# CIN tower on one core: pair products in place, 117-row transfers with fields outermost, another order in the first group

### What is the reference?

```python
e = jnp.stack([tbl_f[ids[:, f]] for f in range(39)], axis=1)      # (512, 39, 16)
x0 = xk = e
for W in [f0, f1, f2]:            # (39*39, 128), (128*39, 128), (128*39, 128)
    z = jnp.einsum('bfd,bgd->bfgd', x0, xk).reshape(b, f * g, d)
    cur = jnp.einsum('bpd,pm->bmd', z, W)
    outs.append(cur)
    xk = cur
z = jnp.sum(jnp.concatenate(outs, axis=1), axis=-1)               # (512, 384)
h = jnp.concatenate([z, dense_ctx], axis=1)
h = jnp.maximum(h @ W_top1 + b_top1, 0.0)
h = jnp.maximum(h @ W_top2 + b_top2, 0.0)
y = h @ W_top3
```

### What was edited?

- The pair products are written over the shifted rows (`rows[:, 2 + c]`) in place of two separate buffers; a shifted load then waits for the first-layer matmul that read the slot, not for the pair product.
- The fields and each shifted chunk come by one DMA of 117 rows with fields outermost and the three shifts inside, not by three of 39 rows; the filter's rows are put in the same order on the host. The last chunk has 117 rows too (two shifts and one more that meets zero rows of the filter), so the scratch tensor grows from 59 to 63 rows.
- The transposes take all 117 rows (117 columns of `et` a tile), and `copy_e` takes every third column.
- The next group's first-layer matmuls stand at other banks, the last of them at (tile 2, bank 8) in place of (3, 2), and the transposes at (0, 2) in place of (0, 4). `copy_hi` stands at the start of tile 3 and `split_lo` behind its first bank.
- In the first group these stand at places of their own. GpSimd gathers groups 0 and 1 and half of group 2 ahead of the first pair products, not all of the first three groups, and later gathers two groups ahead, not three. The memsets of `e_block` go to VectorE, the split of `w1` is in four parts, and TensorE runs 16 matmuls on the identity after the first gather.
- SyncE issues group i + 2's write ahead of its loads in the same pass.

```diff
--- before.py
+++ after.py
@@ -22,7 +22,6 @@
 GB = GT * TB
 ROW = GT * P
 SHIFTS = (F + 1) // 2
-EXT = F + SHIFTS
 JC = 3
 KC = JC * F
 NC1 = -(-SHIFTS // JC)
@@ -38,6 +37,9 @@
 LQ = -(-F // LK)
 LREM = F - (LQ - 1) * LK
 LOOKED = 3
+EARLY = 5
+TURN = -(-(NC1 * JC) // LK)
+EXT = F + TURN * LK
 
 ACT_BANKS = (1, 2, 4, 5, 7, 8)
 DVE_BANKS = tuple(b for b in range(NB) if b not in ACT_BANKS)
@@ -51,14 +53,20 @@
 NDENSE = 16
 
 
-LAYER1_AT = {(0, 6): 0, (1, 1): 1, (1, 6): 2, (2, 0): 3, (2, 4): 4, (2, 8): 5, (3, 2): 6}
-E_TURN_AT = (0, 4)
+
+LAYER1_AT = {(0, 4): 0, (0, 9): 1, (1, 3): 2, (1, 7): 3, (2, 1): 4, (2, 4): 5, (2, 8): 6}
+E_TURN_AT = (0, 2)
+FIRST_LAYER1_AT = {(1, 6): 0, (1, 9): 1, (2, 2): 2, (2, 5): 3, (2, 8): 4, (3, 0): 5, (3, 2): 6}
+FIRST_E_TURN_AT = (1, 0)
 GRAM_LAG = 2
 GRAM_AFTER = 0
 GRAM_COPY = 1
 
 SPLIT_FIELDS = 8
-W1_PARTS = [slice(0, 20 * M), slice(20 * M, F * M)]
+W1_HALVES = [slice(0, 20 * M), slice(20 * M, F * M)]
+W1_PARTS = [slice(0, 12 * M), slice(12 * M, 20 * M), slice(20 * M, 32 * M), slice(32 * M, F * M)]
+W1_PART_AT = {0: 0, 3: 1, 5: 2, 8: 3}
+WARM = 16
 W2_CHUNKS = [slice(f * M, min(F, f + SPLIT_FIELDS) * M) for f in range(0, F, SPLIT_FIELDS)]
 
 
@@ -71,10 +79,6 @@
 
 def dve_products_through(b):
     return sum(len(fields(x)) for x in DVE_BANKS if x <= b)
-
-
-def chunk_shifts(c):
-    return min(JC, SHIFTS - c * JC)
 
 
 def cin_tower(nc, ids, bases, table, w0a, w0b, f1, f2, dense_t, w_top1, b_top1, w_top2, b_top2,
@@ -203,27 +207,25 @@
                 eng.wait_ge(pairs_made, (group - 1) * NC1 + c + 1)
 
         def make_pairs(eng, product, group, c, made):
-            m = group * NC1 + c
             if c == 0:
-                eng.wait_ge(a_in[group % 2], 16 * JC * (group // 2 + 1))
-            eng.wait_ge(b_in[c], 16 * chunk_shifts(c) * (group + 1))
-            wait(eng, layer1_chunks, m - 1)
-            k = chunk_shifts(c) * F
-            product(rows[0:k, 2 + NC1 + m % 2, :], rows[0:k, group % 2, :], rows[0:k, 2 + c, :],
+                eng.wait_ge(a_in[group % 2], 16 * (group // 2 + 1))
+            eng.wait_ge(b_in[c], 16 * (group + 1))
+            product(rows[0:KC, 2 + c, :], rows[0:KC, group % 2, :], rows[0:KC, 2 + c, :],
                     ALU.mult).then_inc(made, 1)
 
         @block.sync
         def _(sp):
             sp.dma_start(raw_ids[:, :, :], ids).then_inc(ids_in, 16)
             sp.dma_start(base[:, :], bases).then_inc(ids_in, 16)
-            for h, cols in enumerate(W1_PARTS):
+            for h, cols in enumerate(W1_HALVES):
                 sp.dma_start(w1_raw[:, cols], f1[:, cols]).then_inc(w1_in[h], 16)
 
             def write_rows(group):
+
                 r = group % LOOKED
                 sp.wait_ge(gathered[r], 16 * LQ * (group // LOOKED + 1))
                 at = scratch.offset + group * EXT * ROW
-                full, turn = LQ - 1, SHIFTS // LK
+                full, turn = LQ - 1, TURN
                 sp.dma_start(bass.AP(scratch.tensor, at, [[D, P], [LK * ROW, full], [1, D]]),
                              looked[:, r, 0:full, :]).then_inc(written[r], 16)
                 sp.dma_start(bass.AP(scratch.tensor, at + full * LK * ROW, [[D, LREM * GB], [1, D]]),
@@ -237,24 +239,22 @@
                 if group >= 2:
                     wait_pairs(sp, group - 2, NC1 - 1)
                     sp.wait_ge(e_turned, group - 1)
-                for j in range(JC):
-                    sp.dma_start(rows[j * F:(j + 1) * F, group % 2, :],
-                                 scratch[group, 0:F, :]).then_inc(a_in[group % 2], 16)
+                at = scratch.offset + group * EXT * ROW
+                sp.dma_start(rows[0:KC, group % 2, :],
+                             bass.AP(scratch.tensor, at, [[ROW, F], [0, JC], [1, ROW]])).then_inc(a_in[group % 2], 16)
 
             def load_shifted(group, c):
-                if group >= 1:
-                    wait_pairs(sp, group - 1, c)
-                for j in range(chunk_shifts(c)):
-                    k = c * JC + j
-                    sp.dma_start(rows[j * F:(j + 1) * F, 2 + c, :],
-                                 scratch[group, k:k + F, :]).then_inc(b_in[c], 16)
+                wait(sp, layer1_chunks, (group - 1) * NC1 + c + 1)
+                at = scratch.offset + (group * EXT + c * JC) * ROW
+                sp.dma_start(rows[0:KC, 2 + c, :],
+                             bass.AP(scratch.tensor, at, [[ROW, F], [ROW, JC], [1, ROW]])).then_inc(b_in[c], 16)
 
             def load_block(group):
                 sp.wait_ge(e_tile_made, group + 1)
                 if group >= 2:
                     sp.wait_ge(gram_done, (group - 1) * GT)
                 else:
-                    sp.wait_ge(block_zero, group + 1)
+                    sp.wait_ge(block_zero, 2)
                 for b in range(TB):
                     at = slice(b * D, (b + 1) * D)
                     sp.dma_start(e_block[at, group % 2, :, b, 0:F],
@@ -264,25 +264,21 @@
             load_fields(0)
             for c in range(NC1):
                 load_shifted(0, c)
+            load_block(0)
             write_rows(1)
             load_fields(1)
-            load_shifted(1, 0)
-            load_shifted(1, 1)
-            load_block(0)
-            for c in range(2, NC1):
+            for c in range(NC1):
                 load_shifted(1, c)
-            write_rows(2)
             for i in range(NG - 1):
                 if i + 2 < NG:
+                    write_rows(i + 2)
                     load_fields(i + 2)
-                    for c in range(4):
+                    for c in range(2):
                         load_shifted(i + 2, c)
                 load_block(i + 1)
                 if i + 2 < NG:
-                    for c in range(4, NC1):
+                    for c in range(2, NC1):
                         load_shifted(i + 2, c)
-                if i + 3 < NG:
-                    write_rows(i + 3)
             sp.wait_ge(layer1_chunks, NG * NC1)
             sp.wait_ge(e_turned, NG)
             sp.dma_start(w2, f2).then_inc(w2_in, 16)
@@ -297,10 +293,12 @@
         @block.gpsimd
         def _(pool):
             pool.wait_ge(ids_in, 32)
-            nc.gpsimd.tensor_tensor(idx[:, :, :], raw_ids[:, :, :],
-                                    base[:, :].unsqueeze(1).to_broadcast([P, NG, LQ]),
-                                    ALU.add).then_inc(idx_made, 1)
-            pool.wait_ge(idx_made, 1)
+
+            def make_indices(groups):
+                n = groups.stop - groups.start
+                nc.gpsimd.tensor_tensor(idx[:, groups, :], raw_ids[:, groups, :],
+                                        base[:, :].unsqueeze(1).to_broadcast([P, n, LQ]),
+                                        ALU.add).then_inc(idx_made, 1)
 
             def gather(group, q):
                 r = group % LOOKED
@@ -312,20 +310,26 @@
                     in_offset=bass.IndirectOffsetOnAxis(ap=idx[0:n, group, q:q + 1], axis=0),
                 ).then_inc(gathered[r], 16)
 
-            for group in range(LOOKED):
-                for q in range(LQ):
-                    gather(group, q)
-                if group == 0:
-                    for r in range(2):
-                        nc.gpsimd.memset(e_block[:, r, :, :, :], 0.0).then_inc(block_zero, 1)
-
+            make_indices(slice(0, 1))
+            pool.wait_ge(idx_made, 1)
+            for q in range(LQ):
+                gather(0, q)
+            make_indices(slice(1, NG))
+            pool.wait_ge(idx_made, 2)
+            for q in range(LQ):
+                gather(1, q)
+            for q in range(EARLY):
+                gather(2, q)
             for i in range(NG - 1):
-                ahead = list(range(LQ)) if i + LOOKED < NG else []
+                ahead = list(range(LQ)) if 0 < i < NG - 2 else []
                 for c in range(NC1):
                     make_pairs(pool, nc.gpsimd.tensor_tensor, i + 1, c, pairs_made)
-                    for q in ahead[:2 - c % 2]:
-                        gather(i + LOOKED, q)
-                    ahead = ahead[2 - c % 2:]
+                    for q in ahead[:2]:
+                        gather(i + 2, q)
+                    ahead = ahead[2:]
+                if i == 0:
+                    for q in range(EARLY, LQ):
+                        gather(2, q)
 
             for c, cols in enumerate(W2_CHUNKS):
                 pool.wait_ge(w2_hi_made, c + 1)
@@ -338,7 +342,7 @@
             act.dma_start(ws[0:KC, :], w0a.rearrange("p c m -> p (c m)")).then_inc(w0_in, 16)
             act.dma_start(ws_b, w0b.rearrange("p c m -> p (c m)")).then_inc(w0_in, 16)
             for h, cols in enumerate(W1_PARTS):
-                act.wait_ge(w1_in[h], 16)
+                act.wait_ge(w1_in[h // 2], 16)
                 nc.scalar.copy(w1_hi[:, cols], w1_raw[:, cols]).then_inc(w1_hi_made, 1)
             act.dma_start(wt1[:, :, :], w_top1[0:3 * M, :].rearrange("(c p) n -> p c n", p=P)).then_inc(weights_in, 16)
```

(59 more changed lines are left out.)

### What did one profiled run look like?

How to read it: one execution, slowest core, us unless ns; L and a number is a source line. 1 busy time by engine, 2 the same in 40 slices (tenths; PEclk the granted TensorE clock), 3 DMA queues, 4 the chain that set the end, 5 groups by cost and what they waited for, 6 DMA issues and landing times.

```text
span 683.2 us, 9554 instructions
## 1 busy us (share of the span) xinstructions
PE 632.8 (93%) x2505; PEld 460.2 (67%) x2505; DVE 563.6 (82%) x1177; ACT 517.2 (76%) x1687; POOL 310.6 (45%) x277
## 2 busy tenths in 40 slices
PE   0459999999999999999999999999999999999998
PEld 0127777777777777777777777777777777775583
DVE  0536888989898989888888989898989888899790
ACT  3036888878787888887888878787888887897693
POOL 5878446373636363646446373636361313001500
PEclk9999999999999999999999999999999999999999
DMA  7425413131212222222313131222222200401000
GB/s 255 122 59 146 98 35 91 32 82 35 65 55 60 57 69 51 66 61 51 75 35 91 32 74 43 59 59 65 53 69 49 62 11 5 152 2 32 0 1 0
DMA packets 68075, 42.01 MB, mean 61 GB/s; under 512 B 49563, under 2 KB 52635, under 8 KB 67638
## 3 DMA queue, kind: packets, MB, share of 16 engines
q1 hardware_dynamic: 61666, 38.43, 20.8%
q0 software_dynamic: 5120, 1.29, 2.0%
q10 hardware_dynamic: 1236, 1.70, 0.8%
HBM read 38.16 MB, written 1.94 MB: 59 GB/s over the span
## 4 chain that ended last, share of the span: by engine, by line
PE 75%; DVE 15%; issue 2%; POOL 2%; ACT 1%; DMA 0%; DVEq 0%
PE l L553 18%; PE l L554 16%; PE l L555 16%; PE l L511 13%; DVE cur L451 7%; DVE acc L479 5%; PE gm L520 5%; DVE cur_lo L437 2%; POOL looked L310 1%; PE gm L589 1%; PE l L567 1%; PE gm L587 1%; PE gm L586 1%; DVE cur_lo L492 1%; PE et L501 1%
## 5 line engine op out<-in xcount | busy, mean ns | idle before, releaser
L384 ACT ACTIVATE prod<-l,e_tile 128x128 f32<-128x128 f32 x1536 | 458.0, 507 | 113.1 <-PE l L555 94.0
L553 PE MATMUL l<-w_lo,cur_hi 128*128 128x512 f32 (+1 forms) x640 | 304.9, 476 | 12.2 <-DVE cur_lo L437 10.6
L479 DVE SCALAR_TENSOR_TENSOR acc<-l,e_tile,acc 128x128 f32<-128x128 f32 x704 | 203.6, 342 | 63.4 <-PE l L555 58.7
L212 POOL TENSOR_TENSOR rows<-rows 117x512 f32<-117x512 f32 (+1 forms) x105 | 136.2, 1297 | 244.2 <-PE l L511 243.9
L554 PE MATMUL l<-w_hi,cur_lo 128*128 128x512 f32 (+1 forms) x640 | 247.2, 386 | 0.0
L555 PE MATMUL l<-w_hi,cur_hi 128*128 128x512 f32 (+1 forms) x640 | 246.8, 386 | 0.0
L451 DVE TENSOR_REDUCE cur<-prod 128x64 f32<-128x1664 f32 x128 | 239.9, 1875 | 0.1
L310 POOL DMA_INDIRECT looked<-table,idx x160 | 159.1, 994 | 36.2 <-issue 28.8
L553 PEld LDWEIGHTS l<-w_lo,cur_hi 128*128 128x128 f32 x640 | 120.4, 188 | 67.1 <-issue 17.0
L554 PEld LDWEIGHTS l<-w_hi,cur_lo 128*128 128x128 f32 x640 | 120.7, 189 | 45.5 <-issue 25.5
L555 PEld LDWEIGHTS l<-w_hi,cur_hi 128*128 128x128 f32 x640 | 120.3, 188 | 24.4
(11 more groups left out here) (43 smaller groups left out, 179.9 us busy)
## 6 DMA issues: line engine op xcount, KB each, us to landing
rows<-scratch SPq DMA_DIRECT2D x368, 78.0 KB
looked<-table,idx POOLq DMA_INDIRECT x160, 2.6
rows<-f SPq DMA_DIRECT2D x1, 2496.0 KB, 9.5
e_block<-e_tile SPq DMA_DIRECT2D x128, 9.8 KB
gram<-f SPq DMA_DIRECT2D x1, 1280.0 KB, 8.3
gram<-f SPq DMA_DIRECT2D x1, 1216.0 KB, 11.1
scratch<-looked SPq DMA_DIRECT2D x16, 72.0 KB, 2.3
wt<-w_top ACTq DMA_DIRECT2D x1, 768.0 KB, 4.5
```

Source lines behind the costliest of these rows:

```text
L212: product(rows[0:k, 2 + NC1 + m % 2, :], rows[0:k, group % 2, :], rows[0:k, 2 + c, :], ALU.mult).then_inc(made, 1)
L384: last = nc.scalar.activation(prod[:, par, :, r * FB + j], l2[k % RING][:, j * M:(j + 1) * M], ACT.Copy, scale=e_tile[:, i % 2, q, f:f + 1])
L479: nc.vector.scalar_tensor_tensor(total, part, scale, acc[:, a, :], ALU.mult, ALU.add).then_inc(dve_products, 1)
L553: nc.tensor.matmul(out, hi, w1_lo[:, cols], start=True, stop=False)
```

### How long did it take before?

| | us |
|---|---|
| median of 3 runs | 686.84 (685.72 to 686.87) |
| the profiled execution: its time, its span | 685.15, 683.2 |
| busy PE (TensorE), DVE (VectorE), ACT (ScalarE), POOL (GpSimd) | 632.8, 563.6, 517.2, 310.6 |
| PE waits for the first rows from scratch (line 501) | 28.7 in 2 waits, longest 26.0 |
| PE waits for DVE's `cur_lo` (L553 after L437) | 10.6 in 15 waits, longest 0.7 |
| PE waits for POOL's pair products (L511 after L212) | 4.1 in one wait |
| POOL: indirect gathers (L310), pair products (L212) | 159.1 (x160), 136.2 (x105) |

### What did the forecast say?

TensorE's order was taken to bound the kernel; the terms -12.3 + 3.9 - 4 - 5.8 = -18.2 us gave 668.5 us. No range was given for the total; the slower case was 690 us.

### What happened to the run time?

Faster: a run takes 2.3% less time than it did.

The changed kernel takes 670.05 us, median of four runs (669.6 to 671.65), against 686.86 for the kernel before: a ratio of 0.9766 with a 95% interval of 0.9744 to 0.9788. The medians are 16.8 us apart; by the ratio it is 16.1 us.

What follows compares the result with a forecast made beforehand.

Steps and rivals of the forecast that it cites:

- The first group: Group 1's first products and first-layer matmuls: TensorE's 4.1 us wait and the slow stretch behind it go, 5.8 us less.
- the credit to GpSimd: First group: GpSimd reaches group 1's products before TensorE wants them, so the 4.1 us wait and slow stretch go, 5.8 us.
- The wait at each group's start: TensorE's wait for VectorE's low half at group starts: gone at 14 of 15 boundaries, 0.88 us each, 12.3 us less.
- its way to end slower: Tile 3 of every group: TensorE runs out of free banks, waits 1 us or more; with slower transposes, late products, 690 us.
- The transposes: Four transposes a group move 117 columns, not 39: 0.26 us more a group, 3.9 us added, bounds 2 and 8.
- The head: Group 0's seven first-layer matmuls, 9.45 us against 6.0 at later pace: busy TensorE and fewer transfers give about 4 us less.

### Why was the prediction right in its total and wrong in its terms?

The forecast was 668.5 us; 670.05 was measured, 16.8 us less than before where 18.2 were forecast. Direction and size held, but all four terms of the sum were off. That their errors cancelled was luck.

**The main cause.** The largest single part of the gain lies in the first group, and comes from where TensorE's program places the next group's transposes and first-layer matmuls. From the first second-layer matmul to group 1's first `gm` matmul (the product of `cur2` with the fields) the kernel before took 44.83 us and the changed one 36.15. With the later places put alone into the kernel before, that stretch took 37.09 us and the kernel 680.2 us beside 686.9. In the kernel before, TensorE, which runs its program in order, came to the transposes 2.7 us before their rows and to the first pair product 4.1 us before it was made, and the matmuls of the next stretch ran at half rate. These are its rows:

```profile
45.23 0.45 PE L501 MATMUL et<-const_sb,rows 39*128 39x39 f32 x4 [2.73 <-DMA rows<-scratch]
...
51.32 2.07 PE L511 MATMUL l<-rows,ws 117*128 117x512 f32 x2 [4.06 <-POOL rows L212]
```

Later places let second-layer work, which needs neither, fill that time. The second part of the gain, 5.4 us net, is from the order in the other groups (earlier first-layer matmuls and an earlier split into `cur_hi` and `cur_lo`), the third, 2.0 us, from the wider transposes.

**The first group (forecast 5.8 us, measured 8.7).** The forecast counted the 4.1 us wait and the slow stretch behind it. It left out the 2.7 us wait of the transposes for the rows, which stood in the list of TensorE's waits inside an entry of two, 28.7 us in total with 26.0 the longest. 5.8 and 2.7 make 8.5. It also gave the credit to GpSimd reaching the products earlier. With all gathers put back ahead of the products, and nothing else, the stretch stayed at 36.16 us, though the first product came 4.3 us later. With the old places put back alone in the changed kernel it was 38.11 us. So the later places remove 7.7 us of the old 44.83 by themselves, and the rest of the change, which has the first product begun at 45.88 us in place of 50.00, would have removed 6.7 by itself. They remove the same waits; only the last 2.0 us need the places. The credit to GpSimd was thus a way that would have worked but was not needed. The 8.7 us is itself uncertain: in the kernel before with only the transposes widened, the same stretch took 46.10 us.

**The wait at each group's start (forecast 12.3 us, measured 5.4).** This step failed most: it counted the whole wait as won. The wait for `cur_lo` did go at 14 of 15 starts, as forecast, and putting the old order back brought all 15 back. But VectorE's load did not shrink: in a group's last tile it has the split (0.69 us) and two sums of 1.87 us to do ahead of bank 6's products, and TensorE needs that bank for bank 1 of the next group. The chain of work that ended last in the changed kernel shows it:

```profile
140.30 0.68 DVE cur_lo L452
140.98 1.79 DVE cur L466
142.77 0.83 DVE acc L494 x4
143.60 0.12 issue
143.72 1.87 DVE cur L466
145.60 1.04 DVE acc L494 x4
146.64 0.04 issue
146.68 0.50 PE l L574
```

VectorE runs from the split to the last product of bank 6 without a pause of more than 0.12 us, and 0.04 us later TensorE starts. With the order of these groups put back alone in the changed kernel the 14 groups took 510.13 us in place of 503.12. So the order was worth 0.50 us a group, 7.0 in all, not 0.88; the wait of 0.35 us that came in its place makes up most of the difference. Cutting the split to 64 of 512 columns, which leaves the rest out, made the 14 groups 5.5 us shorter and closed the gap at bank 1; that names VectorE's load as the cause. The last group gives 1.6 us back (31.20 us in place of 29.60). It has no first-layer matmuls among its second-layer ones, so VectorE seems to be the slower engine there. The start times of its four `gm` matmuls are 7.8 us apart behind the first pair and 8.4 between the first two, where the kernel before needed 7.2 for the first two, because the wait at the group's start had let VectorE catch up. Of this last reading the distances are shown. That VectorE sets them is borne out in part: with the split cut to 64 columns the first distance was 7.97 us and the last group took 30.77. No run isolated the rest.

The forecast had this as its way to end slower: TensorE out of banks in tile 3, waiting as long as before. The mechanism was real. Its size was 0.35 us at the boundary, not 1 us or more.

**The transposes (forecast 3.9 us more, measured 2.0 less).** The forecast worked from the extra columns. The narrow form had a cost that the columns don't show: its weight load started 0.54 us after the load ahead of it, the 117-row one 0.23 us after. With the wide transposes alone in the kernel before, a group took 0.14 us less, half of it ahead of the first transpose, and the load itself took 142 ns for 117 rows against 140 for 39. "TensorE: Matmul & The Clock Gate" of the Trainium skill, section "LDWEIGHTS (loading the stationary operand)", says that the columns and not the rows set a load's time; the trace agrees, 140 and 142 ns at 128 columns. The Trainium skill's "TensorEngine Tiling", section "Key Properties", says that a change of the tiling mode drains TensorE. The late start of the 39-row load, with 0.35 us idle ahead of it, would fit such a drain if these loads count as another mode than the 128-row ones; no run here varied the row count otherwise, so that stays open.

**The head (forecast 4 us less, measured between 0 and 1.5).** From the first write to the first second-layer matmul it was 18.94 us before and 17.46 after, but 18.0 to 18.9 in four other kernels with the same head, and 18.94 without the identity matmuls, where the whole kernel took 670.8 us. Group 0's matmuls followed their rows: VectorE's products waited for the DMA in nearly every case where before they had waited for TensorE. The identity matmuls ended before the rows came, and the waits for the rows could bring the half rate back: in three of the five kernels that have them the granted clock fell to 0.50 after such a wait, and the stretch took 18.6 to 18.9 us. In the profiled pair the first write was also 0.8 us later, so up to the first second-layer matmul only 0.7 us were gained.

### What carries over to other kernels?

In an engine that runs its program in order, work for the next stage should stand where its inputs are surely there; the chain of waits shows how early it stands, and moving it later cost nothing measurable here as long as other work filled the time. When a wait on an engine's result is moved away, add up that engine's work between the two marks: if it is about as long as the stretch, the wait comes back at the next buffer that it frees, at a smaller size. Check the sum of a forecast against marks that both traces have, stretch by stretch, since a right total can hide terms that cancel.

### What did the runs show of the hardware?

- Four transposes of 39 rows between 128-row matmuls cost 0.56 us of TensorE's time, four of 117 rows 0.42. The weight loads stood idle for 0.35 us ahead of the narrow form and not ahead of the wide one; 0.07 us of the 0.14 lie ahead of the first transpose.
- TensorE at half rate behind a wait: in the kernel before it was busy 0.26 of 4 us and then ran at a granted clock of 0.50, the 1.2 GHz level, and two first-layer records took 2.07 us in place of 1.02. The rows are two stretches of the kernel before:

```profile
47.00:51.00 4.00, 0.26 (x2) 0.00 (x0) 1.13 (x4) 1.01 (x5) 3.36 (x4) 0.99 0.19 22
51.00:54.00 3.00, 2.68 (x4) 1.50 (x5) 0.00 (x0) 0.00 (x0) 2.51 (x4) 0.50 0.43 115
```

  The Trainium skill's "TensorE: Matmul & The Clock Gate", section "What's actually happening", has two levels, full and half, and says that throttled is the default and activity releases it. The rows agree: 0.50 behind the idle stretch, 1.00 in the same stretch of the changed kernel, where TensorE was busy throughout.
- One DMA of 117 rows in place of three of 39 took 1.02 us of the queue's issue time against 1.13 for the fields, and 5.77 against 8.23 us for group 0's seven chunks. The first product of group 0 was begun 8.03 us after the first write to scratch, against 7.20 before, so fewer issues did not bring the rows earlier.
